# First groups reordered: three mixes and two LoRA-A products first, high weights ahead of low ones

### What does this kernel compute?

```python
# x (64, 32, 512), weights (16, 32, 32), condition (64,)
xm = jnp.einsum('bct,bcd->bdt', x, weights[condition])      # the mix
xf = xm.reshape(2048, 512)
base = xf @ base_W.T                                        # 512 -> 512
logits = xf @ gate_W.T                                      # 28 experts
top_vals, top_idx = jax.lax.top_k(logits, 2)
top_probs = softmax(top_vals)
gate_full = zeros((2048, 28)).at[arange(2048)[:, None], top_idx].add(top_probs)
h = einsum('nd,erd->ner', xf, lora_A)                       # 28 x 8 = 224
h = h * (gate_full * 2)[:, :, None]
out = x + (base + einsum('ner,eor->no', h, lora_B)).reshape(64, 32, 512)
```

### Which lines change?

The warm-up is 32 matmuls of 128 columns instead of 8 of 512. x of groups 1 and 2 is loaded one place earlier. TensorE does three mixes (the third into the free bank out_ps[2]) and the LoRA-A products of groups 0 and 1 (two hl_ps banks) before the first base product. `base` is split in two; for groups 0 and 1 both products on high weights come ahead of both on low weights. `project` takes high and low y by halves of the contraction. ScalarE and VectorE follow in a new order for the first groups. y has four buffers instead of three, and the outputs rotate through three banks. Diff, cut:

```diff
@@ -14,9 +14,9 @@
 P = 128
 TOP8 = 8
 SCALING = 16 / 8
-WARM_UP = 8
+WARM_UP = 32
 BLOCK_BUFS = 4
-Y_BUFS = 3
+Y_BUFS = 4

 ...
-        idle = sb("idle", [P, 512], BF16)
+        idle = sb("idle", [P, P], BF16)
 ...
-        hl_ps = ps("hl_ps", [P, 512])
+        hl_ps = [ps(f"hl_ps{i}", [P, 512]) for i in range(2)]
 ...
+        yT_of = [yT_ps[g % 2][:] for g in range(GROUPS)]
+        yT_of[2] = out_ps[2][:].rearrange("p (k d) -> p k d", k=TC)
 ...
@@ -155,10 +157,10 @@
 
             sp.dma_start(mix_w[:], mix_weights).then_inc(mix_w_loaded, 16)
             load_x(0)
+            load_x(1)
             load_hl(0)
-            load_x(1)
+            load_x(2)
             load_hl(1)
-            load_x(2)
             for k in range(TC):
                 sp.dma_start(base_w[:, k, :], base_v[:, k, :]).then_inc(base_w_loaded[k], 16)
             load_x(3)
@@ -249,18 +251,22 @@
                 act.wait_ge(base_w_loaded[k], 16)
                 nc.scalar.copy(base_w_hi[:, k, :], base_w[:, k, :]).then_inc(base_w_hi_ready, 1)
 
+            mixed_hi(0)
             hl_w_split(0)
-            mixed_hi(0)
+            mixed_hi(1)
             hl_w_split(1)
-            mixed_hi(1)
-            for k in range(TC):
+            mixed_hi(2)
+            for k in range(TC - 1):
                 base_w_split(k)
-            mixed_hi(2)
             gate_ratio(0)
+            base_w_split(TC - 1)
             act.wait_ge(lb_loaded, 16)
             nc.scalar.copy(lb_hi[0:EK], lb[0:EK]).then_inc(lb_hi_ready, 1)
             turned_hi(0)
-            for g in range(1, GROUPS):
+            gate_ratio(1)
+            mixed_hi(3)
+            turned_hi(1)
+            for g in range(2, GROUPS):
                 gate_ratio(g)
                 if g + 2 < GROUPS:
                     mixed_hi(g + 2)
 ...
-                nc.vector.tensor_tensor(result[g % 2][:], out_ps[g % 2][:], x_all[:, g, :], ALU.add
+                nc.vector.tensor_tensor(result[g % 2][:], out_ps[g % 3][:], x_all[:, g, :], ALU.add
 ...
@@ -354,20 +360,25 @@
                 last = nc.vector.tensor_copy(blocks[own, 0, own],
                                              mix_w[own, bass.ds(picks[b], 1), :].rearrange("p a d -> p (a d)"))
             last.then_inc(first_placed, 1)
+            mixed_lo(0)
             hl_w_split(0)
-            mixed_lo(0)
+            mixed_lo(1)
             hl_w_split(1)
-            mixed_lo(1)
             top_two(0)
+            mixed_lo(2)
+            gating(0)
             base_w_split(2)
-            gating(0)
             base_w_split(3)
-            mixed_lo(2)
+            top_two(1)
+            turned_lo(0)
             dve.wait_ge(lb_hi_ready, 1)
             nc.vector.tensor_tensor(lb_lo[0:EK], lb[0:EK], lb_hi[0:EK].bitcast(F32), ALU.subtract
                                     ).then_inc(lb_lo_ready, 1)
-            turned_lo(0)
-            for g in range(1, GROUPS):
+            gating(1)
+            mixed_lo(3)
+            finish(0)
+            turned_lo(1)
+            for g in range(2, GROUPS):
                 top_two(g)
                 gating(g)
                 if g < LAST:
@@ -388,33 +399,35 @@
                 pe.wait_ge(blocks_placed, g + 1)
                 if g == 0:
                     pe.wait_ge(first_placed, 1)
-                if g > 1:
+                if g > 2:
                     pe.wait_ge(y_lo_ready, g - 1)
                 for k in range(TC):
-                    last = nc.tensor.matmul(yT_ps[g % 2][:, k, :], x_all[:, g, k * P:(k + 1) * P],
+                    last = nc.tensor.matmul(yT_of[g][:, k, :], x_all[:, g, k * P:(k + 1) * P],
                                             blocks[:, g % BLOCK_BUFS, :], start=True, stop=True)
                 last.then_inc(mixed, 1)
 
             def project(g):
-                i = g % Y_BUFS
+                hl, i = hl_ps[g % 2], g % Y_BUFS
                 pe.wait_ge(y_hi_ready, g + 1)
-                if g > 0:
-                    pe.wait_ge(gated_ready, g)
-                for k in range(TC):
-                    if g == 0 and k % 2 == 0:
-                        pe.wait_ge(hl_w_hi_ready, k // 2 + 1)
-                    nc.tensor.matmul(hl_ps[:, 0:HL], y_hi[i][:, k, :], hl_w_hi[:, k, :], start=(k == 0), stop=False)
-                pe.wait_ge(y_lo_ready, g + 1)
-                for k in range(TC):
-                    nc.tensor.matmul(hl_ps[:, 0:HL], y_lo[i][:, k, :], hl_w_hi[:, k, :], start=False, stop=False)
+                if g > 1:
+                    pe.wait_ge(gated_ready, g - 1)
+                for n in range(2):
+                    if g == 0:
+                        pe.wait_ge(hl_w_hi_ready, n + 1)
+                    for k in (2 * n, 2 * n + 1):
+                        nc.tensor.matmul(hl[:, 0:HL], y_hi[i][:, k, :], hl_w_hi[:, k, :], start=(k == 0), stop=False)
+                    if n == 0:
+                        pe.wait_ge(y_lo_ready, g + 1)
+                    for k in (2 * n, 2 * n + 1):
+                        nc.tensor.matmul(hl[:, 0:HL], y_lo[i][:, k, :], hl_w_hi[:, k, :], start=False, stop=False)
                 for k in range(TC):
                     if g == 0 and k % 2 == 0:
                         pe.wait_ge(hl_w_lo_ready, k // 2 + 1)
-                    last = nc.tensor.matmul(hl_ps[:, 0:HL], y_hi[i][:, k, :], hl_w_lo[:, k, :], start=False,
+                    last = nc.tensor.matmul(hl[:, 0:HL], y_hi[i][:, k, :], hl_w_lo[:, k, :], start=False,
                                             stop=(k == TC - 1))
                 last.then_inc(hl_done, 1)
 
-            def base(g, bank, cols=slice(0, D_OUT)):
+            def base_on_hi(g, bank, cols=slice(0, D_OUT)):
                 i = g % Y_BUFS
                 for k in range(TC):
                     if g == 0:
@@ -423,6 +436,9 @@
                                      start=(k == 0), stop=False)
                     nc.tensor.matmul(out_ps[bank][:, cols], y_lo[i][:, k, :], base_w_hi[:, k, cols],
                                      start=False, stop=False)
+
+            def base_on_lo(g, bank, cols=slice(0, D_OUT)):
+                i = g % Y_BUFS
                 for k in range(TC):
                     if g == 0:
                         if k < POOL_LO:
@@ -460,30 +476,41 @@
 
             pe.wait_ge(idle_zeroed, 1)
             for _ in range(WARM_UP):
-                nc.tensor.matmul(gT_ps[:].rearrange("p a b -> p (a b)"), idle[:, 0:P], idle[:], start=True, stop=True)
+                nc.tensor.matmul(gT_ps[:, 0, 0:P], idle[:], idle[:], start=True, stop=True)
             mix(0)
             mix(1)
+            mix(2)
             project(0)
-            mix(2)
-            base(0, 0)
+            project(1)
+            base_on_hi(0, 0)
             turn(0)
-            for g in range(1, LAST):
+            base_on_hi(1, 1)
+            base_on_lo(0, 0)
+            base_on_lo(1, 1)
+            mix(3)
+            lora(0, 0)
+            turn(1)
+            for g in range(2, LAST):
                 project(g)
-                if g > 1:
-                    pe.wait_ge(result_ready, g - 1)
-                base(g, g % 2)
-                lora(g - 1, (g - 1) % 2)
+                if g > 2:
+                    pe.wait_ge(result_ready, g - 2)
+                base_on_hi(g, g % 3)
+                base_on_lo(g, g % 3)
+                lora(g - 1, (g - 1) % 3)
                 if g + 2 < GROUPS:
                     mix(g + 2)
                 turn(g)
             project(LAST)
+            pe.wait_ge(result_ready, LAST - 2)
+            base_on_hi(LAST, LAST % 3, left)
+            base_on_lo(LAST, LAST % 3, left)
+            lora(LAST - 1, (LAST - 1) % 3)
+            turn(LAST)
             pe.wait_ge(result_ready, LAST - 1)
-            base(LAST, 1, left)
-            lora(LAST - 1, 0)
-            turn(LAST)
-            base(LAST, 2, right)
-            lora(LAST, 1, left)
-            lora(LAST, 2, right)
+            base_on_hi(LAST, (LAST + 1) % 3, right)
+            base_on_lo(LAST, (LAST + 1) % 3, right)
+            lora(LAST, LAST % 3, left)
+            lora(LAST, (LAST + 1) % 3, right)
```

More of the change, by code:

```diff
@@ L88, in mixed_lora_ffn @@
         yT_ps = [ps(f"yT_ps{i}", [P, TC, P]) for i in range(2)]
-        hl_ps = ps("hl_ps", [P, 512])
+        hl_ps = [ps(f"hl_ps{i}", [P, 512]) for i in range(2)]
         gT_ps = ps("gT_ps", [P, EC, 256])
         out_ps = [ps(f"out_ps{i}", [P, D_OUT]) for i in range(3)]
-        h_ps = hl_ps[:, 0:ER].rearrange("p (e r) -> p e r", r=RANK)
+        h_ps = [hl_ps[i][:, 0:ER].rearrange("p (e r) -> p e r", r=RANK) for i in range(2)]
+        yT_of = [yT_ps[g % 2][:] for g in range(GROUPS)]
+        yT_of[2] = out_ps[2][:].rearrange("p (k d) -> p k d", k=TC)
         idle_zeroed = sem("idle_zeroed")
@@ L223, in mixed_hi @@
                     act.wait_ge(based, g - Y_BUFS + 1)
-                nc.scalar.copy(y_hi[g % Y_BUFS][:], yT_ps[g % 2][:]).then_inc(y_hi_ready, 1)
```

(11 more changed lines are left out.)

### What did one profiled run look like?

One profiled execution on the slowest core, in us unless ns is written; L12 is line 12 of the kernel. 1 busy time (PEld: TensorE's weight loads), 2 busy tenths in 40 slices (PEclk: granted clock), 3 DMA queues, 4 the chain that ended last, 5 costly groups with the idle time before them and its releaser, 6 DMA issues.

```text
span 117.3 us, 2039 instructions
## 1 busy us (share of the span) xinstructions
PE 112.4 (96%) x666; PEld 96.9 (83%) x666; DVE 61.1 (52%) x202; ACT 27.5 (23%) x72; POOL 18.3 (16%) x72
## 2 busy tenths in 40 slices
PE   5999699999999999999999999999999999999990
PEld 2688398989898898989889898989889898988890
DVE  2175782644728263653827264562926274473641
ACT  4079430212112040212103030212204021211110
POOL 3517783202001020202002020200000000000000
PEclk9999999999999999999999999999999999999999
DMA  2999999302002020201102020200202020100204
GB/s 97 316 343 347 308 386 386 126 0 78 14 0 89 6 89 0 89 0 41 57 0 89 0 89 0 89 3 10 85 0 89 0 89 6 73 16 0 89 29 150
DMA packets 6267, 10.79 MB, mean 92 GB/s; under 512 B 658, under 2 KB 1426, under 8 KB 6258
## 3 DMA queue, kind: packets, MB, share of 16 engines
q1 hardware_dynamic: 6256, 10.68, 26.1%
q10 hardware_dynamic: 2, 0.00, 0.0%
HBM read 6.48 MB, written 4.19 MB: 91 GB/s over the span
## 4 chain that ended last, share of the span: by engine, by line
PE 86%; DMA 5%; SPq 3%; DVE 2%; ACT 1%; issue 1%; DVEq 0%
PE out_ps L432 12%; PE out_ps L422 12%; PE out_ps L424 12%; PE yT_ps L394 10%; PE out_ps L453 6%; PE out_ps L457 6%; PE out_ps L455 6%; PE hl_ps L406 6%; PE hl_ps L409 6%; PE hl_ps L413 6%; DMA base_w<-base_wT 5%; PE gT_ps L443 3%; SPq L163 1%; SPq L146 1%; SPq L150 1%
## 5 line engine op out<-in xcount | busy, mean ns | idle before, releaser
L422 PE MATMUL out_ps<-base_w_hi,y_hi 128*128 128x512 f32 (+1 forms) x68 | 25.8, 383 | 0.0
L424 PE MATMUL out_ps<-base_w_hi,y_lo 128*128 128x512 f32 (+1 forms) x68 | 25.5, 379 | 0.0
L324 DVE TENSOR_TENSOR result<-out_ps,x_all 128x512 f32<-128x512 f32 x15 | 10.4, 691 | 28.8 <-PE out_ps L457 28.8
L190 POOL COPY blocks<-mix_w 32x32 f32 x62 | 14.2, 230 | 53.7 <-PE yT_ps L394 48.6
L224 ACT CAST y_hi<-yT_ps 128x512 fp32r<-128x512 f32 x16 | 9.4, 586 | 53.4 <-PE yT_ps L394 53.4
L394 PEld LDWEIGHTS yT_ps<-blocks,x_all 128*128 128x128 f32 x128 | 17.4, 200 | 2.1 <-DMA x_all<-x 0.9
L432 PE MATMUL out_ps<-base_w_lo,y_hi 128*128 128x512 f32 (+1 forms) x68 | 18.1, 382 | 0.9 <-DVE base_w_lo L343 0.8
L394 PE MATMUL yT_ps<-blocks,x_all 128*128 128x128 f32 x128 | 17.8, 284 | 0.2 <-DMA x_all<-x 0.2
L276 DVE TENSOR_TENSOR y_lo<-yT_ps,y_hi 128x512 fp32r<-128x512 f32 x16 | 11.0, 690 | 10.7 <-ACT y_hi L224 10.7
L432 PEld LDWEIGHTS out_ps<-base_w_lo,y_hi 128*128 128x128 f32 x68 | 12.3, 188 | 4.1 <-DVE base_w_lo L343 1.2
L422 PEld LDWEIGHTS out_ps<-base_w_hi,y_hi 128*128 128x128 f32 x68 | 12.8, 188 | 2.2 <-ACT base_w_hi L250 0.4
(11 more groups left out here) (39 smaller groups left out, 97.3 us busy)
## 6 DMA issues: line engine op xcount, KB each, us to landing
x_all<-x SPq DMA_DIRECT2D x16, 256.0 KB, 7.6
out<-result SPq DMA_DIRECT2D x15, 256.0 KB, 2.0
base_w<-base_wT SPq DMA_DIRECT2D x4, 256.0 KB, 5.4
hl_w<-hl_wT SPq DMA_DIRECT2D x2, 252.0 KB, 4.4
lb<-lora_b SPq DMA_DIRECT2D x1, 448.0 KB, 7.7
mix_w<-mix_weights SPq DMA_DIRECT2D x1, 256.0 KB, 2.7
out<-result SPq DMA_DIRECT2D x2, 128.0 KB, 1.7
cond<-condition ACTq DMA_DIRECT2D x1, 0.2 KB
```

The lines of the kernel that those rows point to most:

```text
L190: last = nc.gpsimd.tensor_copy(blocks[own, g % BLOCK_BUFS, own], mix_w[own, bass.ds(picks[b], 1), :].rearrange("p a d -> p (a d)"))
L422: nc.tensor.matmul(out_ps[bank][:, cols], y_hi[i][:, k, :], base_w_hi[:, k, cols], start=(k == 0), stop=False)
L424: nc.tensor.matmul(out_ps[bank][:, cols], y_lo[i][:, k, :], base_w_hi[:, k, cols], start=False, stop=False)
```

### How long did it take before?

| | before |
|---|---|
| median of 3 runs | 119.32 us (118.71 to 119.66) |
| profiled execution: time, span | 119.06 us, 117.3 us |
| TensorE busy, granted clock | 112.4 us (96%), 1.0 |
| VectorE, ScalarE, GpSimd busy | 61.1, 27.5, 18.3 us |
| TensorE's waits by the view of waits: first zeros; low base weights; x | 1.2 us; 0.8 us; 0.2 us |
| warm-up: 8 matmuls of 512 columns | 1.19 to 4.78 us |
| TensorE busy in 5:10, 10:15, 15:20 | 4.84, 4.12, 5.00 us |
| TensorE busy in 110:117.3 | 4.62 us |

### What did the forecast say?

TensorE, busy 96% of the span, bounds the kernel, and only its head can gain: the head's work ends near 19.5 instead of 21.31 us, so 119.32 less 1.8 gives 117.5 us, range 116.4 to 118.8.

### Faster or slower?

Faster: a run takes 1.4% less time than it did.

The change took the kernel to 117.51 us (117.27 to 118.0, 4 runs), with the kernel before measured beside it at 119.49 us: ratio 0.9862, 95% interval [0.9826, 0.9899]. This ratio is not the quotient of the two medians, which is 0.983 and lies in the interval. The profiled execution took 117.42 us with a span of 115.6 us, 1.7 less than before.

A forecast was written before the change was run, and what follows sets the result against it.

The forecast's parts named there:

- 13.75 of work: Head: TensorE's products up to 21.31 us in the kernel before would take 13.75 us at full pace.
- Only the head can give time back: Steady loop: from the second group on TensorE repeats a group every 6.67 us without a wait, so only the head can gain.
- 2.15 us were lost to gaps, the low weights' wait 0.79 of it: Head before: 19.16 was possible instead of 21.31; 0.79 waited for low base weights, the rest for high parts or y.
- The second LoRA-A product stands where the first base product waited: Head, new order: this product fills the first base product's place, so the parts waited for have later uses; no separate size.
- The first mix stays 0.83 us slow: Head start: the first mix took 1.89 us against 1.06 later; this 0.83 was counted as staying.
- a gap of some 0.3 us stays: First LoRA-A product: it can't end before about 10.1 us, which leaves TensorE a gap of some 0.3 us.
- a chain on VectorE: Head: four passes of 0.68 us, low y and low LoRA-A weights in turn, from 7.14 to 9.86, stay as a bound.
- short warm-up matmuls leaving TensorE slow until the first LoRA-A product has ended: Head: slow pace adds 3.5 us over two mixes and that product, giving 121.0 us; slower had chance 0.07.

### Why was the prediction right?

**Main cause.** The kernel went from 119.49 to 117.51 us because TensorE, the engine that sets the end, stands idle less while the weights arrive and are split in the first 20 us: in the profiled executions, with the same work done, the LoRA-A product of group 2 starts at 19.63 instead of 21.31 us, and everything behind that takes 96.0 us in both. The new order of products is what gains, and the order of loads lets it: the new loads and warm-up with the old order gave a ratio of 0.9983 [0.9955, 1.0012], nothing; the new order with the old loads reached that start at 20.44, 0.87 us of gain; both together 1.68 us. The warm-up is not what gains: with the old one put back, the first mix started at 4.58 and ran slow as in the kernel before, and the idle time up to that start was 0.53 us (19.69 less 4.58, 13.75 of work and 0.83 of slow mix) where it had been 2.15. What is not taken apart: the orders of ScalarE and VectorE, the high and low y by halves, and the third bank went with the order of products each time. And the shares are read from one trace of each kernel; the times don't part them (0.9862 and 0.9889 for the new order with new and old loads, with intervals that overlap).

**"Only the head can give time back": right.** A group takes 6.67 us before and 6.68 after.

**"2.15 us were lost to gaps, the low weights' wait 0.79 of it": right.** The low base products stopped waiting. Of the rest, which the prediction put down to waits for a high part or for y, 0.36 us was a wait for a low part too, GpSimd's second: the three low products from 12.17 to 13.39 took 1.22 us, and 0.86 where the part was there (new loads and warm-up with the old order). Timelines of TensorE and of its weight loads in the kernel before:

```profile
12.17 1.22 PE L432 MATMUL out_ps<-base_w_lo,y_hi 128*128 128x512 f32 x3
```

```profile
12.65 0.30 PEld L432 LDWEIGHTS out_ps<-base_w_lo,y_hi 128*128 128x128 f32 x2 [0.52 <-POOL base_w_lo L210]
```

With each low product put straight behind its high one again, 0.49 us of the gain was lost in the trace, as VectorE's low parts were again late for group 0.

**"The second LoRA-A product stands where the first base product waited": right in kind, its size only roughly measured.** With that product put behind the first high base product, that base product took 0.72 us more, and 0.39 came back at the turn; the net was 0.30 us in the trace and not clear of the noise in the time.

**"The first mix stays 0.83 us slow" and "a gap of some 0.3 us stays": both wrong in the profiled execution, and they cancelled.** For the start of the LoRA-A product of group 2 the sum was: start of the first mix 4.58, work 13.75, slow first mix 0.83, gaps 0.3: 19.46. Measured: start 4.30, work 13.75, no slow mix, gaps 1.58: 19.63. The prediction took as the only bound left a chain on VectorE, the four passes that make low parts of y and of the LoRA-A weights. In the profiled execution that chain started at 6.08 instead of 7.14 and held nothing up. The head had two other bounds: x of groups 1 and 2 from memory (the second and third mix waited 0.23 and 0.45 us for x in the profile's count, and 1.18 us were idle between the mixes in all, 8.18 less 4.30 less 2.70), and the gating of group 0, held by GpSimd (0.39 us; with GpSimd's second pass moved behind the gating that wait was gone, and the stretch from the first LoRA-A product to that of group 2 took 11.05 us, the bare work, instead of 11.45). That is why a faster first mix bought nothing: with the warm-up of before put back, the first mix ran slow again, and the kernel took 117.56 us, as much as with the new one. There the predicted chain did show: it ran from 7.15 to 9.63, the first LoRA-A product ended at 10.02, and the gaps came to 0.53 us, most of it (0.39) in that product. So the sum held for the work and for the gain; but in the profiled execution the split of the rest between a slow mix and waiting was off by 1.1 us one way (0.28 of start, 0.83 of mix) and 1.3 the other, and that these cancelled was luck.

**The rival, short warm-up matmuls leaving TensorE slow until the first LoRA-A product has ended, 121.0 us: it did not come about.** That product took 1.49 us (8.18 to 9.67), the same as in the steady loop. In the kernel with GpSimd's pass moved the first mix did run slow after the same 32 matmuls, but the product took 1.48 us (8.50 to 9.98).

**Loads.** The prediction had the order of loads in no term. The old order under the new products cost 0.81 us, since the third mix, now ahead of the first LoRA-A product, waited for x of group 2 until 8.08 instead of 7.26. That is one execution of each: with the new order of loads x of group 2 let the third mix start between 7.25 and 7.67 in five traces, so the 0.81 is good to some 0.4.

### What carries over to other kernels?

When an engine that sets the end waits in the head for operands that other engines are still making, put its products in the order in which their operands become ready, and the loads in the order in which the products then take them: here neither the loads alone (nothing) nor the order of products alone (0.87 of 1.68 us) gave the gain. Price a faster first step only up to the next thing that arrives by another way: here a load that landed later and a gating chain swallowed the faster first mix whole. After a reordering, look again for passes of two engines that now fall together, above all a short pass on the path beside a long one off it.

### What did the runs show of the hardware?

**A short VectorE pass waited out a GpSimd pass.** `second`, a pass of the gating over 128x28, took 1.17, 0.88, 1.16, 0.88 and 1.14 us in the five kernels with the new order in which GpSimd subtracted 128x512 beside it; each time it ended 0.03 to 0.04 us after GpSimd's pass. With that pass moved it took 0.29 us. In the two kernels with the old order it also took 0.29, as it started only 0.20 and 0.24 us before GpSimd's pass ended. Not every VectorE pass waited: the low part of y of group 2, at 10.49 beside the same GpSimd work, took 0.67 us, no more than its usual 0.69. The Trainium skill, "SBUF — State Buffer", section "SBUF: two separate sides", says that VectorE and GpSimd share one pair of ports as an exclusive lock, and that, where the VectorE pass takes that pair (in a two-port mode, or with two inputs in SBUF), the later one is blocked for the whole instruction of the other. These numbers agree with that; whether this form of VectorE pass takes the shared pair was not tried apart.

**The pace of the first mix isn't fixed by the warm-up.** The profile shows a granted clock of 1.0 from the start, yet the 512-column warm-up matmuls start 0.43 us apart, 1.2 columns per ns, the pace of the lower level of 1.2 GHz. After 3.59 us of them the first mix took 1.89 us before, and two mixes 2.71 us with the old warm-up put back. After the 32 short ones, the same number of columns, the first mix took 1.13 us in the profiled executions of the change and of the kernel with the old loads; after the change ScalarE began to cast its result 1.16 us after its start. In the kernel with GpSimd's pass moved ScalarE began 1.84 us after it, and in that with each low product straight behind its high one 2.06 us, though the code of TensorE up to there is the same. The Trainium skill, "TensorE: Matmul & The Clock Gate", Part 1, says that the number of slow matmuls at the start of one kernel varies from run to run; the traces agree, one of each kernel. So 32 short ones don't make the first mix fast each time, and here it made no difference to the time.
